# Half of a bucket count's comparisons moved from VectorE to GpSimd beside a bitonic sort

## The edit

Of the first part's 49 comparisons, the 24 of odd buckets are made by GpSimd, in a loop of its own ahead of its other work, with a semaphore of their own. VectorE makes the 25 of even buckets, one after each of the first 25 sort operations. The four buffers stay as they are, and so does TensorE's order: it waits for one engine's comparison or the other's by the parity of the bucket. The size steps begin after the 43rd of the sort operations, before it was the 50th. The counts of the other three parts stay on VectorE.

```diff
+        NB_EVEN, SIZES_FROM = -(-NB // 2), 42
...
             def count_bucket(k, b):
                 i = k * NB + b
-                e.wait_ge(s_in_bucket, i + 1)
+                if k:
+                    e.wait_ge(s_in_bucket, NB_EVEN + i - NB + 1)
+                elif b % 2:
+                    e.wait_ge(s_in_bucket_odd, b // 2 + 1)
+                else:
+                    e.wait_ge(s_in_bucket, b // 2 + 1)
...
             for i in range(SORT_STEPS):
                 sort_step(0, i)
-                if i < NB:
-                    count_bucket(0, i)
-                if 1 <= i - NB <= size_steps:
-                    size_step(0, i - NB - 1)
-            for i in range(SORT_STEPS - NB - 1, size_steps):
+                if i < NB_EVEN:
+                    count_bucket(0, 2 * i)
+                if 1 <= i - SIZES_FROM <= size_steps:
+                    size_step(0, i - SIZES_FROM - 1)
+            for i in range(SORT_STEPS - SIZES_FROM - 1, size_steps):
                 size_step(0, i)
...
+            e.wait_ge(s_hi, 2)
+            for b in range(1, NB, 2):
+                if b >= NIB:
+                    e.wait_ge(s_bucket_ps, b - NIB + 1)
+                e.tensor_scalar(in_bucket[b % NIB][:, 0:ng[0], :].rearrange("p g j -> p (g j)"), bucket_tiles(0), float(b), None, ALU.is_equal).then_inc(s_in_bucket_odd, 1)
```

More of the change, by code:

```diff
@@ L108, in gnn_ffn @@
         s_hi, s_lo_all, s_keys, s_one = sem("s_hi"), sem("s_lo_all"), sem("s_keys"), sem("s_one")
-        s_in_bucket, s_bucket_ps, s_size, s_size_ps = sem("s_in_bucket"), sem("s_bucket_ps"), sem("s_size"), sem("s_size_ps")
+        s_in_bucket, s_in_bucket_odd, s_bucket_ps, s_size, s_size_ps = sem("s_in_bucket"), sem("s_in_bucket_odd"), sem("s_bucket_ps"), sem("s_size"), sem("s_size_ps")
         s_sort, s_code_ps, s_codes = sem("s_sort"), sem("s_code_ps"), sem("s_codes")
```

## The program it belongs to

```python
def _L0_gnn_ref(x, edge_index, edge_attr, W_down, b_down, W_time, b_time, W_fusion, b_fusion, W_up, b_up):
    n = x.shape[0]
    node_feat = jax.nn.relu(x @ W_down.T + b_down)
    time_feat = jax.nn.relu(edge_attr @ W_time.T + b_time)
    src = edge_index[0]
    sums = jax.ops.segment_sum(time_feat, src, num_segments=n)
    counts = jax.ops.segment_sum(jnp.ones((time_feat.shape[0],), jnp.float32), src, num_segments=n)
    node_time_feat = sums / jnp.maximum(counts, 1.0)[:, None]
    combined = jnp.concatenate([node_feat, node_time_feat], axis=-1)
    fused = jax.nn.relu(combined @ W_fusion.T + b_fusion)
    return x + fused @ W_up.T + b_up
```

## Baseline

| | |
|---|---|
| time, median of 3 runs | 2243.22 us (2241.32 to 2252.83) |
| the profiled execution's own time | 2244.37 us |
| its span in the profile | 2242.6 us |
| PE busy | 2087.0 us (93%) |
| VectorE (DVE) busy | 1858.4 us (83%) |
| ScalarE (ACT) busy | 1319.5 us (59%) |
| GpSimd (POOL) busy | 1192.9 us (53%) |
| mean granted TensorE clock | 0.971 of full speed |

### One profiled run, no edit

One profiled execution on the slowest core, in us unless ns is written; L12 is line 12 of the kernel. 1 busy time (PEld: TensorE's weight loads), 2 busy tenths in 40 slices (PEclk: granted clock), 3 DMA queues, 4 the chain that ended last, 5 costly groups with the idle time before them and its releaser, 6 DMA issues.

```text
span 2242.6 us, 78514 instructions
## 1 busy us (share of the span) xinstructions
PE 2087.0 (93%) x29478; PEld 1763.4 (79%) x29502; DVE 1858.4 (83%) x5547; ACT 1319.5 (59%) x2811; POOL 1192.9 (53%) x940
## 2 busy tenths in 40 slices
PE   5788778899999999999999999978879999999998
PEld 1677667799999899999989999978866666666666
DVE  9997878899999899999968888869986767676765
ACT  2687778777777867777787777720004444444443
POOL 0688887887777787777777777730001111111110
PEclk7899999999999999999999999989999999999999
DMA  2233444677888677787767788757760212121211
GB/s 82 92 123 122 149 157 135 180 229 228 244 245 245 190 209 229 224 265 234 224 198 228 229 246 251 230 170 204 209 182 22 64 43 64 43 64 44 64 43 39
DMA packets 251780, 361.16 MB, mean 161 GB/s; under 512 B 35216, under 2 KB 225354, under 8 KB 250222
## 3 DMA queue, kind: packets, MB, share of 16 engines
q1 hardware_dynamic: 207972, 236.08, 38.4%
q0 software_dynamic: 43200, 119.22, 14.5%
q10 hardware_dynamic: 234, 0.85, 0.1%
HBM read 208.01 MB, written 197.15 MB: 181 GB/s over the span
## 4 chain that ended last, share of the span: by engine, by line
PE 75%; DVE 9%; DMA 5%; ACT 4%; issue 4%; DVEq 2%; POOL 1%; SPq 0%; ACTq 0%; POOLq 0%
PE bank L676 20%; PE moved L647 16%; PE bank L763 10%; PE bank L633 7%; PE moved L776 6%; PE bank L651 4%; DMA arena<-table 3%; DMA table<-arena 2%; PE bank L803 2%; DVE arena L995 2%; PE bank L660 2%; DVEq L1080 1%; DVE arena L996 1%; DVE arena L1176 1%; ACT arena L1444 1%
## 5 line engine op out<-in xcount | busy, mean ns | idle before, releaser
L1644 POOL DMA_INDIRECT table<-arena x832 | 1068.5, 1284 | 366.1 <-issue 271.5
L1444 ACT ACTIVATE arena<-moved 128x588 bf16<-128x588 f32 x832 | 546.9, 662 | 196.8 <-PE moved L647 153.4
L647 PE MATMUL moved<-arena 128*128 128x196 bf16 x4992 | 596.7, 256 | 8.5 <-ACT arena L1444 7.3
L647 PEld LDWEIGHTS moved<-arena 128*128 128x128 f16 x4992 | 457.3, 99 | 83.2 <-ACT arena L1444 16.7
L1438 ACT ACTIVATE arena<-bank 128x512 f32<-128x512 f32 x624 | 372.7, 597 | 199.2 <-PE bank L633 152.0
L1176 DVE TENSOR_TENSOR arena<-arena 128x3072 f16<-128x3072 f16 x208 | 364.6, 1753 | 27.1 <-PE moved L647 25.7
L1097 DVE TENSOR_TENSOR sums<-sums,bank 128x130 f32 x960 | 273.6, 285 | 103.3 <-PE bank L676 73.7
L676 PE MATMUL bank<-arena 128*128 128x64 bf16 (+1 forms) x8640 | 325.1, 193 | 27.4 <-DVE arena L1077 13.9
L676 PE MATMUL bank<-arena,w_all 128*128 128x64 bf16 (+1 forms) x8640 | 323.5, 193 | 11.4 <-DVE sums L1097 5.7
L676 PEld LDWEIGHTS bank<-arena 128*128 128x128 bf16 x8640 | 302.6, 98 | 32.4 <-DVE arena L1077 22.0
L676 PEld LDWEIGHTS bank<-arena,w_all 128*128 128x128 bf16 x8640 | 301.7, 98 | 15.6 <-issue 8.8
(11 more groups left out here) (234 smaller groups left out, 2537.5 us busy)
## 6 DMA issues: line engine op xcount, KB each, us to landing
arena<-table SPq DMA_DIRECT2D x320, 441.0 KB
arena<-in_attr SPq DMA_DIRECT2D x208, 144.0 KB
table<-arena POOLq DMA_INDIRECT x832
x_ln<-arena SPq DMA_DIRECT2D x98, 128.0 KB
arena<-in_x SPq DMA_DIRECT2D x97, 128.0 KB
arena<-x_ln SPq DMA_DIRECT2D x24, 512.0 KB, 4.8
out_rows<-arena SPq DMA_DIRECT2D x24, 512.0 KB, 3.3
fused_node<-arena SPq DMA_DIRECT2D x98, 32.0 KB
```

Source lines behind the costliest of these rows:

```text
L647: mm = e.matmul(moved8[:, 4 * (n % 2) + h, 0:PW], slot_hot[s % NSLOT][:, t, h * P:(h + 1) * P], upper(s, 0, PW)[:, t, :], start=j == 0, st ...
L1444: e.activation(row_buf[n % NROWS], moved8[:, 4 * (n % 2):4 * (n % 2) + 3, 0:PW], ACT.Copy).then_inc(s_rows, 1)
L1644: e.indirect_dma_start(out=tables[k], out_offset=bass.IndirectOffsetOnAxis(ap=dest[s % NDEST][:, a:a + 1], axis=0), in_=row_buf[n % NROWS] ...
```

## Measured

Slower: a run takes 0.82% more time than it did.

The changed kernel took 2262.99 us (median of 10 runs, 2258.68 to 2268.61), against 2243.95 us (2241.32 to 2252.83, 10 runs) for the kernel before on the same chip. The ratio is 1.0082, 95% interval 1.0067 to 1.0097: 18.4 us slower, between 15.0 and 21.8. The profiled execution has a span of 2264.2 us.

A forecast was written before the change was run, and what follows sets the result against it. VectorE's instruction stream was taken to bound the first 57 us. GpSimd's pace, 24 x (0.75 - 0.45) = 7.2 us more, less 1.5 us saved, made about +6 us: 2249 us, range 2240 to 2262.

The forecast's parts named there:

- What bounds the stretch: First 57 us: VectorE's instruction stream is the limit, so a microsecond won or lost there passes whole to the end.
- The gain of 24 sort operations with no comparison behind them: VectorE's first sort: taking away one comparison saves 0.06 us, and 24 save about 1.5 us.
- That the sort would be tied to GpSimd's pace: First 25 sort steps: TensorE's ordered counting and four buffers make VectorE wait for GpSimd, 7.2 us more.
- The size of GpSimd's comparison: GpSimd's odd comparisons: estimated 0.65 us each, between ramp and addition, plus 0.1 us lost between instructions.
- The rival, that the two engines shut each other out: Sort steps: GpSimd's 0.65 us and VectorE's 0.45 us in turn, 15.6 us more, 2257 us; chance one in four.
- The case for the other side: First sort: GpSimd keeps the ramp's 0.47 us, the sort never stalls, sizes find inputs ready; 2241 us.

## Looking back

### Why the prediction was wrong

The forecast was 2249 us, with a range of 2240 to 2262 us, against 2243 us before; measured were 2262.99 us. The main cause: a comparison of 128x416 takes GpSimd 1.28 us, five times VectorE's 0.26 us and seven times the 0.18 us of issue that it filled there; every odd bucket stands in the order of counting, and with four buffers the sort advanced one operation per odd bucket, every 1.35 us instead of 0.45 us. By the 26th sort operation this had cost 19.0 us (38.80 us against 19.83 us), and the kernel became 18.4 us slower. With a buffer for each odd bucket and the even ones counted first, so that nothing of the sort waited for GpSimd, the loss fell from 18.4 us to 8.1 us. With all 49 comparisons on VectorE in the changed schedule it was gone within the noise (ratio 1.0004, 0.9991 to 1.0017; the first one-hot build 3.05 us late).

- **What bounds the stretch, and that a loss there passes whole to the end.** Right: the first one-hot build of the main loop came 18.1 us later, the end 18.4 us.
- **The gain of 24 sort operations with no comparison behind them, 1.5 us.** The reason was right, the size a little high. An exchange must wait for the one before it, so a comparison in between fills time that would be empty. From the 26th sort operation to the first one-hot build VectorE took 74.75 - 38.80 = 35.95 us, before 56.64 - 19.83 = 36.81 us: 0.9 us saved, with one exchange still stretched by 0.3 us. With all comparisons on VectorE in the changed schedule it took 59.69 - 24.08 = 35.61 us: 1.2 us saved.
- **That the sort would be tied to GpSimd's pace.** Right: the waits in bucket order are there (TensorE waited 10.6 us for GpSimd's comparisons), and the step took GpSimd's period, 1.35 us.
- **The size of GpSimd's comparison, 0.65 us, and 0.75 us with the gap between two.** This is the step that failed. It was set between a two-input addition (1.06 us for 416 elements, worked out) and a write-only ramp (0.47 us), as an estimate for one input, and no row stood behind the 0.1 us for the gap. Measured, 1.28 us and a gap of 0.07 us: dearer than the addition. With VectorE busy for only 35% of the time beside it, it took 1.25 us, so nearly all of it is GpSimd's own cost. By the measured period the prediction's own sum, 24 x (1.35 - 0.45) = 21.6 us less 1.5 us, would have given 20 us and 2263 us, close to what was measured. Its 0.45 us is the commonest step; the first 25 averaged (19.83 - 7.83) / 25 = 0.48 us. The Trainium skill (GPSIMD Engine Reference, "3.1 Elementwise — side-by-side cycle accounting") gives 1.8 cycles an element at 1.2 GHz as the best case of a tight loop, by which 416 elements would be an estimated 0.62 us; the trace shows twice that.
- **The rival, that the two engines shut each other out.** Given one in four, with 0.65 us + 0.45 us a step. They do disturb each other, though only in part: strictly in turn a step would have taken 1.28 + 0.45 = 1.73 us, and it took 1.35 us. With 12 comparisons on GpSimd and no waiting, VectorE lost 0.46 us for each, and reached the 37th sort operation at 30.57 us instead of 25.02 us. There, while GpSimd worked through one comparison, VectorE finished about four instructions at their usual length and about two that were 0.05 to 0.34 us longer. In the changed kernel this need not add to the waiting: 0.45 + 0.46 = 0.91 us is less than GpSimd's 1.35 us, so it would mostly fill time that would have been a wait, which fits VectorE seeming busy there. No run takes the stretching away and leaves the waiting, so this is argued and not shown. The Trainium skill (SBUF — State Buffer, "Who interferes with whom") says that a VectorE instruction with two SBUF inputs contends with a GpSimd instruction that reads SBUF, and that for VectorE's two-port modes whoever issues first keeps the shared ports for its whole instruction while the other fully blocks. The first agrees with the exchanges of 0.55 us, though most exchanges kept their 0.21 us. A block for GpSimd's whole instruction the trace doesn't show: nothing on VectorE was held for 1.28 us, and its one-input comparisons took at most 0.58 us in place of 0.26 us.
- **The case for the other side, 2241 us.** It took the ramp's 0.47 us for the comparison and no stall. By the forecast's own terms, with its 0.1 us between two, even that was too slow for a step of 0.45 us: 24 x (0.57 - 0.45) = 2.9 us more, less 1.5 us, is a loss of 1.4 us and not a gain.
- **The range, 2240 to 2262 us.** Its upper end lay 5 us above the rival's 2257 us, which has the same 0.65 us in it. An engine's time for an operation that no row shows was the widest unknown of the sum, and the range moved it by hardly anything: a cost equal to the addition's 1.06 us, the nearest row, already gives 24 x (1.16 - 0.45) = 17 us less 1.5 us, that is 2259 us.

What isn't separated: how much the earlier start of the sizes (the first size step behind the 44th sort operation, before behind the 51st) does by itself. It is part of the run with everything on VectorE, whose whole difference from before is 3.05 us at the first one-hot build. Of that, 4.25 us come from doubling up comparisons in the first 25 steps (the 26th operation at 24.08 us instead of 19.83 us), and 1.2 us are won back later. What makes GpSimd's comparison cost more than its addition stays open too: no run changed the type or the operation.

### What to carry to other kernels

Moving small elementwise work from VectorE to GpSimd frees only what it fills on VectorE; in a chain of dependent instructions that was 0.05 us of a 0.26 us instruction (1.2 us over 24). Price it on the other engine by the nearest row and not by something below it, and multiply by the number of turns wherever an ordered consumer and a few buffers tie the two engines together. Then look for stretched instructions as well as for waits: a busy engine beside a working GpSimd may be held up without a wait in the list.

### What the runs showed of the hardware that was not expected

- GpSimd's one-input comparison in 16 bits (128x416, 1.25 to 1.28 us) is dearer than its two-input f32 addition (2.1 ns an element and 0.18 us fixed, which gives 1.06 us for 416). Why was not tried.
- GpSimd's comparison stretches about two VectorE instructions beside it, 0.46 us in all, and is itself stretched by 2 to 3% (1.246 us to 1.277 us).
- The column of TensorE's granted clock read 1.00 in a stretch where its matmuls ran at the lower level (1.2 GHz). Windows of before, then of after (us from:to, length, busy us and count of PE, PEld, DVE, ACT, POOL, then the granted clock, DMA share, GB/s):

```profile
15.00:25.00 10.00, 9.61 (x44) 2.73 (x42) 10.00 (x65) 0.00 (x0) 0.00 (x0) 1.00 0.18 44
25.00:35.00 10.00, 6.95 (x28) 1.81 (x28) 9.79 (x42) 0.00 (x0) 0.00 (x0) 0.60 0.01 2
35.00:45.00 10.00, 2.56 (x7) 1.43 (x6) 8.88 (x42) 0.00 (x0) 0.00 (x0) 0.50 0.00 0
```

```profile
15.00:25.00 10.00, 6.56 (x31) 3.07 (x29) 8.41 (x22) 0.00 (x0) 9.45 (x8) 1.00 0.16 38
25.00:35.00 10.00, 6.31 (x30) 3.08 (x30) 8.28 (x24) 0.00 (x0) 9.52 (x9) 1.00 0.00 0
45.00:55.00 10.00, 0.77 (x3) 0.77 (x4) 9.34 (x35) 0.00 (x0) 0.00 (x0) 1.00 0.00 0
```

  Before, the column falls to 0.60 and then 0.50 of full speed (1.2 GHz in place of 2.4 GHz), from 27 us on, after TensorE had been busy for 96% of 15 to 25 us; after the change, it reads 1.00 up to 86 us, even with TensorE nearly idle from 45 to 55 us. The durations of the matmuls into `moved` say otherwise. First the kernel before at 59.5 to 62.5 us and at 84.5 to 88 us, then the changed kernel at 76 to 79 us (the windows' rows, and the line's view in each):

```profile
59.50:62.50 3.00, 3.00 (x22) 2.06 (x20) 3.00 (x5) 2.30 (x4) 1.09 (x1) 0.50 0.00 0
L647 PE MATMUL moved<-arena x14: 367/367/367, 59.2 to 62.1; 128*128 128x196 bf16 x14
84.50:88.00 3.50, 3.00 (x33) 2.38 (x31) 3.40 (x10) 2.74 (x6) 2.42 (x3) 1.00 0.44 137
L647 PE MATMUL moved<-arena x18: 248/252/253, 84.6 to 87.2; 128*128 128x196 bf16 x18
```

```profile
76.00:79.00 3.00, 2.35 (x13) 1.75 (x13) 3.00 (x4) 1.75 (x4) 0.00 (x0) 1.00 0.00 0
L653 PE MATMUL moved<-arena x12: 322/367/367, 76.7 to 78.8; 128*128 128x196 bf16 x12
```

  The same matmul took 367 ns at 0.50 and 252 ns at 1.00 before the change; after it, 367 ns where the column reads 1.00. So at its first blocks the main loop ran at the lower level in both kernels, the 1.00 at the head of a trace is not to be trusted without the durations, and the mean granted clocks of the two traces (0.971 and 0.979) don't compare. The end moved by what the first one-hot build had moved (18.4 us, 15.0 to 21.8, and 18.1 us), so the clock has no visible part in the result.
